# An eight-core vision tower: the constants set inside the patch stage, and its weights loaded in six parts

**Profiler page.** How to read it: one execution, slowest core, us unless ns; L and a number is a source line. 1 busy time by engine, 2 the same in 40 slices (tenths; PEclk the granted TensorE clock), 3 DMA queues, 4 the chain that set the end, 5 groups by cost and what they waited for, 6 DMA issues and landing times. The chain is left out here.

```text
span 987.1 us, 17006 instructions; the slowest of 8 cores (973.9 to 987.1 us)
## 1 busy us (share of the span) xinstructions
PE 783.6 (79%) x5386; PEld 679.2 (69%) x5386; DVE 719.7 (73%) x1709; ACT 551.6 (56%) x1722; POOL 402.5 (41%) x409
## 2 busy tenths in 40 slices
PE   3856768767678987888888888888888888888856
PEld 3645657657667766877777777777777767777745
DVE  1363324231177899799999999999999999999931
ACT  2132232223355668476677866778757786677721
POOL 1000000010034455466655666556655566555630
PEclk9856857665657799678887788878978797887865
DMA  7203223300000101020110101201101011000010
GB/s 180 87 1 112 67 58 100 101 1 1 1 0 1 58 2 58 1 58 6 55 59 1 58 13 47 59 2 58 35 25 59 1 59 31 29 1 1 1 35 5
DMA packets 17265, 37.67 MB, mean 38 GB/s; under 512 B 4407, under 2 KB 11088, under 8 KB 16952
## 3 DMA queue, kind: packets, MB, share of 16 engines
q1 hardware_dynamic: 17176, 36.59, 13.1%
HBM read 36.47 MB, written 0.11 MB: 37 GB/s over the span
## 5 line engine op out<-in xcount | busy, mean ns | idle before, releaser
L1771 POOL TENSOR_TENSOR m_hid<-m_hid,m_rows 128x432 f32<-128x432 f32 x256 | 279.8, 1098 | 272.7 <-DVE m_hid L1784 212.5
L1805 PE MATMUL ps<-m_hid,ident 128*128 128x216 f32 x1024 | 308.9, 441 | 2.2 <-POOL m_hid L1771 2.0
L1784 DVE TENSOR_TENSOR_SCAN m_hid<-m_decay,ps 128x432 f32<-128x432 f32 x256 | 261.2, 1041 | 0.9 <-ACT m_decay L1720 0.6
L1805 PEld LDWEIGHTS ps<-m_hid,ident 128*128 128x128 f32 x1024 | 220.7, 239 | 8.2 <-POOL m_hid L1771 3.9
L1720 ACT ACTIVATE m_decay<-m_dt,m_a_neg 128x70 f32<-128x70 f32 x768 | 196.8, 340 | 0.0
L1762 DVE TENSOR_TENSOR ps<-m_dtu,ps 128x432 f32<-128x432 f32 x256 | 150.8, 601 | 1.1
L1733 POOL TENSOR_TENSOR m_exponent<-m_dt,m_a_neg 128x432 f32<-128x432 f32 x128 | 116.4, 919 | 18.4 <-DVE m_dt L1667 18.4
L1692 PE MATMUL ps<-m_parts,m_pick 96*128 96x72 bf16 x1024 | 81.3, 225 | 45.4 <-DVE m_parts L1628 35.2
L1692 PEld LDWEIGHTS ps<-m_parts,m_pick 96*128 96x128 bf16 x1024 | 68.5, 118 | 68.1 <-DVE m_parts L1628 39.6
L1539 ACT ACTIVATE m_eu<-m_eu 128x216 f32<-128x216 f32 x32 | 12.3, 383 | 110.1 <-DVE m_eu L1530 110.1
L1745 ACT ACTIVATE m_decay<-m_exponent 128x420 f32<-128x420 f32 x128 | 69.0, 539 | 4.4 <-POOL m_exponent L1733 4.3
(11 more groups left out here) (279 smaller groups left out, 1158.9 us busy)
## 6 DMA issues: line engine op xcount, KB each, us to landing
m_w_in<-in_m_w_in SPq DMA_DIRECT2D x16, 576.0 KB
m_w_scan<-in_m_w_scan SPq DMA_DIRECT2D x16, 313.5 KB
m_w_mid<-in_m_w_mid SPq DMA_DIRECT2D x16, 223.5 KB
m_diag_d<-in_m_diag_d SPq DMA_DIRECT2D x16, 192.0 KB
moe_w<-in_moe_w SPq DMA_DIRECT2D x2, 1344.0 KB, 10.0
f_w<-in_f_w SPq DMA_DIRECT2D x4, 576.0 KB, 5.3
m_w_dt<-in_m_w_dt SPq DMA_DIRECT2D x16, 73.5 KB
f_w<-in_f_w SPq DMA_DIRECT2D x2, 384.0 KB
```

The costliest lines, as they stand in the source:

```text
L1771: pool.tensor_tensor(mine, mine, spread(rows[:, s % 2, unit, :]), ALU.mult).then_inc(sem["pool_read"], 1)
L1784: dve.tensor_tensor_scan(unit_of(hid, s, unit).rearrange("p n j t -> p (n j t)"), unit_of(decay, s, unit).rearrange("p n j t -> p (n j t)" ...
L1805: last = pe.matmul(ps[:, Y_BANK, :JW], ident[:, :], hid[:, s % 2, n, :, :].rearrange("p j t -> p (j t)"), start=False, stop=unit == SUM_OR ...
```

**Timings so far.**

| what | value |
|---|---|
| three runs, median (lowest to highest) | 983.28 us (982.63 to 988.53) |
| profiled execution, its own time / span of its slowest core | 988.91 / 987.1 us |
| spans of the 8 cores | 973.9 to 987.1 us |
| their mean granted TensorE clock | 0.781 (core of 973.9 us) to 0.773 (core of 987.1 us) |
| PE, DVE, ACT, POOL busy, share of the span | 79%, 73%, 56%, 41% |
| granted clock, 17.9 to 24.0 us / 24.0 to 29.2 us | 0.73 / 0.50 |
| matmuls of the second token norm, 4 of 96x4 outputs, 21.93 us | 0.80 us together |
| bytes before the attention weights: patches / token gain / patch weights | 432 / 108 / 576 KB |
| masks; attention weights; table of the router (its last load) | 243 KB; 4 x 576 KB; 672 KB |

**Reference program.**

```
def _patchify(x):                       # (b, 3, 96, 96) -> (b, 36, 768)
    ...
def _rmsnorm2d(x, weight):
    ms = jnp.mean(jnp.square(x), axis=(-2, -1), keepdims=True)
    return x * jax.lax.rsqrt(ms + EPS) * weight

p = _rmsnorm2d(_patchify(x), g1)        # g1: 36 x 768
y = p @ W.T + b                         # W: 192 x 768
h = _rmsnorm2d(y, g2)                   # g2: 36 x 192
# then attention (the first one with a mask that leaves out the diagonal),
# experts, local attention, FFN, rotary attention, selected block,
# 16 Mamba layers, experts
```

**Patch.** The constants' block is gone. Its work stands in the patch block: GpSimd sets the constants ahead of its gains, ScalarE converts the identity behind its six squares and the masks behind its last root. A slice of the weights, 768 bytes of each partition, is now loaded right behind each slice of the patches, in place of two halves of 2,304 bytes for each partition, and TensorE waits for each slice. The masks are loaded between the patch block's own loads and those of the attention.

```diff
         masks = sb(ctx, "masks", [TW, 4, 3 * TW], BF16)
-        with ExitStack() as st:
-            masks_f = sb(st, "masks_f", [TW, 4, 3 * TW])
-            identity_made = S("identity_made")
-            with nc.Block() as block:
-                @block.sync
-                def _(sp):
-                    sp.dma_start(masks_f[:, :, :], a["masks"]).then_inc(loaded("const").counted(16), 16)
-
-                @block.gpsimd
-                def _(pool):
-                    pool.memset(ident[:, :], 0.0).then_inc(identity_made.sem, 1)
-                    pool.memset(eps[:, 0:1], LN_EPS)
...
-                @block.scalar
-                def _(act):
-                    act.wait_ge(identity_made.sem, identity_made.at(2))
-                    act.activation(ident_bf[:, :], ident[:TW, :TW], ACT.Copy)
-                    act.wait_ge(loaded("const").sem, loaded("const").total)
-                    act.activation(masks[:, :, :], masks_f[:, :, :], ACT.Copy)
...
                             sp.dma_start(pT[:, k, :], a["patches"][:, k, :]).then_inc(loaded(f"patches{k}").counted(16), 16)
                             if k == 0:
                                 sp.dma_start(g1[:, :, :], a["tok_g1"]).then_inc(loaded("tok_gain").counted(16), 16)
-                        for half in range(2):
-                            ks = slice(3 * half, 3 * half + 3)
-                            sp.dma_start(wt[:, ks, :], a["tok_w"][:, ks, :]).then_inc(loaded(f"tok_w{half}").counted(16), 16)
+                            sp.dma_start(wt[:, k, :], a["tok_w"][:, k, :]).then_inc(loaded(f"tok_w{k}").counted(16), 16)
                         for tile, src in ((bt[:, :], a["tok_b"]), (g2[:, :, :], a["tok_g2"])):
                             sp.dma_start(tile, src).then_inc(loaded("tok").counted(16), 16)
+                        sp.dma_start(masks_f[:, :, :], a["masks"]).then_inc(loaded("const").counted(16), 16)
                         for group, pairs in held["l0_attention"][1] + held["l0_ffn"][1]:
...
+                        act.wait_ge(identity_made.sem, identity_made.at(2))
+                        act.activation(ident_bf[:, :], ident[:TW, :TW], ACT.Copy)
+                        act.wait_ge(constants_set.sem, constants_set.at(3))
                         act.wait_ge(ms_made.sem, ms_made.at(1))
...
                         act.activation(s2[:, :], ps[:CP, 7, :B], ACT.Sqrt, bias=eps[:CP, 1:2],
                                        scale=1.0 / N).then_inc(root.sem, 1)
+                        act.wait_ge(loaded("const").sem, loaded("const").total)
+                        act.activation(masks[:, :, :], masks_f[:, :, :], ACT.Copy)
 
                     @block.gpsimd
                     def _(pool):
+                        pool.memset(ones_mean[:, :], 1.0 / C).then_inc(constants_set.sem, 1)
...
+                        pool.memset(ident[:, :], 0.0).then_inc(identity_made.sem, 1)
+                        pool.memset(ones_row[:, :], 1.0)
+                        pool.wait_ge(identity_made.sem, identity_made.at(1))
+                        pool.affine_select(out=ident[:, :], in_=ident[:, :], compare_op=ALU.not_equal, fill=1.0,
+                                           base=0, pattern=[[-1, 128]], channel_multiplier=1).then_inc(identity_made.sem, 1)
                         pool.wait_ge(loaded("tok_gain").sem, loaded("tok_gain").total)
...
-                            pe.wait_ge(loaded(f"tok_w{k // 3}").sem, loaded(f"tok_w{k // 3}").total)
+                            pe.wait_ge(loaded(f"tok_w{k}").sem, loaded(f"tok_w{k}").total)
                             pe.wait_ge(gained.sem, gained.at(k + 1))
...
+                        pe.wait_ge(constants_set.sem, constants_set.at(1))
                         pe.wait_ge(summed.sem, summed.at(1))
```

More of the change, by code:

```diff
@@ L654, in patch_embedding @@
                 s2 = sb(st, "tok_s2", [CP, B])
+                masks_f = sb(st, "masks_f", [TW, 4, 3 * TW])
+                identity_made, constants_set = S("identity_made"), S("constants_set")
                 squared, gained, summed, ms_made, root, inv = (S("tok_squared"), S("tok_gained"), S("tok_summed"),
@@ L687, in _ @@
                                        scale=1.0 / N).then_inc(root.sem, 1)
+                        act.wait_ge(loaded("const").sem, loaded("const").total)
+                        act.activation(masks[:, :, :], masks_f[:, :, :], ACT.Copy)
                     @block.gpsimd
                     def _(pool):
+                        pool.memset(ones_mean[:, :], 1.0 / C).then_inc(constants_set.sem, 1)
+                        pool.memset(eps[:, 0:1], LN_EPS).then_inc(constants_set.sem, 1)
+                        pool.memset(eps[:, 1:2], TOK_EPS).then_inc(constants_set.sem, 1)
+                        pool.memset(ident[:, :], 0.0).then_inc(identity_made.sem, 1)
[3 more added lines that the diff above has]
+                                           base=0, pattern=[[-1, 128]], channel_multiplier=1).then_inc(identity_made.sem, 1)
                         pool.wait_ge(loaded("tok_gain").sem, loaded("tok_gain").total)
```

**After the run.** Faster: a run takes 0.58% less time than it did.

| | before | after |
|---|---|---|
| median (lowest to highest), 22 runs each | 983.62 us (981.24 to 1000.12) | 978.60 us (977.44 to 996.33) |
| ratio of after to before | | 0.9942, 95% interval 0.9921 to 0.9963 |
| profiled execution: span of its slowest core | 987.1 us | 982.7 us |
| spans of its 8 cores | 973.9 to 987.1 us | 966.8 to 982.7 us |

The ratio stands for 5.7 us of 983.6 (3.6 to 7.8), and the medians lie 5.0 us apart.

A forecast was written before the change was run, and what follows sets the result against it. The prediction took the first 29 us to wait for transfers, with the attention's loads as next limit and compute bounding the rest. It summed 983.3 - 5.6 = 977.7 us, with a range of 973.8 to 981.8 us.

The forecast's parts named there:

- all patch loads come 4.24 us earlier: Kernel start: without the constants' block the first patch load issues at about 0.75 us, not 4.99, and all patch loads follow.
- the last slice is there near 10.4 us: First loads: patches, gain and weights, 1.14 MB at 142 GB/s, take 8.0 us, with 2 us to the first arrival.
- TensorE works meanwhile: Patch block: TensorE works while loads still come in, leaving one slice of products, 0.9 us, behind the last slice.
- the later end of the means: First norm: the later end claimed for its means, 13.7 us, with the means at about 2.2 us.
- the forecast's early end: First norm: the early end claimed for its means, 12.4 us, with the means at 1.1 us.
- the allowance for a lower clock: First norm: its means take about 2.2 us instead of 1.1 if TensorE is at its lower clock then.
- the serial chain behind is left alone: Behind the first norm's means, which ended at 19.06 us: a serial chain that the change does not touch.
- the attention's loads are the next limit, near 23 us: Ahead of the first attention: its group of loads, issued only some 2 us earlier, lands near 23 us, allowing 6 us.
- the masks cost nothing on the path: Patch block: the masks' conversion moves onto otherwise idle time; ScalarE ends it about when VectorE ends the block.
- what follows keeps its length: Behind the attention's loads: the rest is bound by compute and keeps its length.
- the loads' limit: Ahead of the first attention: the landing of its loads, put near 23 us, allows a saving of 6 us.

**Why the prediction was right, and which terms were off.**

The forecast was 977.7 us, 5.6 us less than before; measured were 978.60 us and a ratio of 0.9942, 5.7 us (3.6 to 7.8).

**The cause.** The kernel is faster because the first attention starts 5.20 us earlier: its first product comes at 24.39 us, on the mean of the eight cores, where before it came at 29.59. The whole change needs nothing behind it to explain its time: when the changed kernel was started later by six memsets (5.2 us), so that its attention began at 29.39 us, it took 984.07 us, ratio to before 0.9989 (0.9971 to 1.0008), and the mean span of its cores was 977.60 us against 977.30 before; with twelve, attention at 34.74 us, it took 988.83 us. The 5.20 us are 7.07 us by which the means of the first norm end earlier (19.48 to 12.41 us), less 1.42 us in the chain between them and the attention's norm, less 0.45 us ahead of the attention (the way from its norm to its first product grew from 3.83 to 4.28 us).

**That all patch loads come 4.24 us earlier, was right for the first alone.** It went out at 0.75 us instead of 4.99, but the last of the six, with the weights' loads between them, at 5.91 instead of near 7.7. The sum didn't rest on this, as it counted bytes from the first load. Folding in the constants' block alone, with the weights still in two halves, put the attention 2.67 us earlier and gave 980.63 us, ratio 0.9944 (0.9917 to 0.9972).

**That the last slice is there near 10.4 us, and that TensorE works meanwhile, was right.** The terms given for it don't quite make this number (0.75 us for the first issue, 2 to the first arrival and 8.0 of transfer are 10.75), nor those given for the later end of the means (10.4 + 0.9 + 2.2 is 13.5, not 13.7). On core 1 the last weight load of the products waits for its slice until 10.54 us; the means end at 12.21 us there and at 12.41 on the mean of the cores. The forecast had 12.4 to 13.7, as it left open that the means run at the lower clock. They took 1.10 us, the same as before, and the granted clock of the stretch was 1.00, the upper of the two levels. So the forecast's early end was met, and the saving up to this point was under-sized: 5.4 to 6.7 us were forecast, 7.07 came on the mean. What was too small is the allowance for a lower clock, which didn't come, and the mark of before, read on one core at 19.06 us where the mean of the eight is 19.48. Splitting the weights alone, with the constants' block kept, put the end of the first norm's means 2.03 us earlier, but the attention only 1.60: 980.83 us, ratio 0.9972 (0.9945 to 1.0).

**That the serial chain behind is left alone, was wrong.** From the end of the means to the attention's norm it took 6.28 us before and 7.70 after. ScalarE's root needs another table, whose load takes 1.28 us. Before, ScalarE had a single wait ahead of the root, and the load went ahead of it: it ran at 11.40 us, while TensorE still worked. The change puts a wait for the constants beside the wait for the means. The trace then puts the wait for the means on the table load itself ("2.29 <-PE ps", idle time that ends with TensorE's means), and the load doesn't begin before 12.30 us. With only the wait for the constants moved ahead of the identity's copy, the load ran at 10.66 us and the chain took 6.32 us again. The trace of the kernel before could have raised the question: an ACT_TABLE_LOAD that ends in idle time is a cost held back by the order of waits, and the diff adds a wait just there. The Trainium skill, ScalarE: Activation LUTs, section "What ACT_TABLE_LOAD costs", gives 1283 ns for the load and 1380 ns more for a drain. The trace agrees on the first (1.28 us); of the second it shows nothing here, as the root begins 1.39 us behind the end of the means, load included.

**That the attention's loads are the next limit, near 23 us, was right in the mark, and on three cores of eight.** The last one landed at 23.41 us on the mean, and three of eight cores waited for it, one of them to 26.41 us. On the mean of the cores this cost the 0.45 us by which the way from the norm to the first product grew; on the other five the norm ended last, as before. What it didn't see is that the end of the layer norm's block depends on SyncE too: on single cores of two variants, issues of 1.5 and 1.6 us instead of 0.4 held the block open past the norm.

**That the masks cost nothing on the path, was right.** On core 1 their conversion ends at 18.34 us and VectorE's last operation of the block at 18.29. Loading them behind the attention's weights, on top of the freed table load, gave 977.98 us, ratio 0.9934 (0.9911 to 0.9958), not told apart from 978.41 us without it.

**That what follows keeps its length, held for the whole change and not in general.** With the constants' block folded in and the weights left in halves, the mean span of a core was 971.39 us, 6.6 less than the 977.95 before, though the attention started only 2.67 us earlier; with the split alone it was 974.20, 3.7 less, for 1.60. The whole change stands at 972.13. So the times don't show clear of noise that the split is worth anything on top of the fold (978.60 and 980.63 us, but ratios to before of 0.9942 and 0.9944), though with it the attention starts 2.53 us earlier. From 160 us to the first exponential of the Mamba layers the granted clock was 0.630 with the fold alone and 0.594 with the whole change, on the mean of the cores of one execution each.

**How the sum held.** It held in part by luck. Two terms were off in opposite directions: more was saved ahead of the means (7.07 us, where the middle of the forecast was 6.0), and 1.4 us were given back in the chain, nearly all of it to the table load, which stood in no term. Together they left the attention's norm 5.65 us earlier; the loads then took 0.45 us, and 5.20 remained. The forecast's 5.6 stands below the 6 us that it gave to the loads' limit, with no term of its own for the difference.

**What stays open.** How much the freed table load is worth in time: it moved the attention by 0.51 us, and the times (978.41 and 978.60 us, ratios 0.9932 and 0.9942) don't resolve that. Nor is it shown what sets the length of the part behind the attention's start, which differs by some 4 us between variants, or why single issues of SyncE take four times their usual length; no run isolated either.

**What to carry to other kernels.**

Where a kernel begins with a wait for memory, as this one does, moving its first loads up brings the first compute forward, until the next group of loads lands last: read that landing (issue plus time to landing) before adding up what is saved. How much of it the whole kernel keeps has to be measured, by putting the same start back by a delay, and on the mean span of the cores as well as on the slowest: here one variant gained 6.6 us for 2.67. When a wait is added on ScalarE next to a change of function, look where the table load ends up: leave only one wait between the last function of the old table and the first of the new, and put the others ahead of an earlier instruction. A block that all engines leave together ends with its slowest member, which may be the engine that only issues loads.

**What the runs showed of the hardware.**

The spans of the cores fall into two groups some 8 us apart: of 216 spans of the kernel before, from 27 executions, 53 lie between 972 and 974 us and 61 between 980 and 982, but only 14 between 976 and 978. Two cores of one execution show where such a difference can arise. In the kernel before, cores 6 and 2 reach the same operation of the first Mamba layer at 294.00 and 294.05 us, and then part. That operation and two windows, first of core 6 and then of core 2 (columns as above):

```profile
294.00 0.38 ACT L1539 ACTIVATE m_eu<-m_eu 128x216 f32<-128x216 f32 x1 [3.58 <-DVE m_eu L1530]
```

```profile
288.00:310.00 22.00, 19.66 (x117) 17.77 (x117) 17.25 (x41) 14.40 (x47) 9.77 (x11) 0.69 0.00 1
310.00:332.00 22.00, 18.92 (x148) 16.23 (x147) 21.76 (x49) 15.31 (x53) 14.35 (x15) 0.92 0.04 6
```

```profile
294.05 0.38 ACT L1539 ACTIVATE m_eu<-m_eu 128x216 f32<-128x216 f32 x1 [3.58 <-DVE m_eu L1530]
```

```profile
288.00:310.00 22.00, 18.27 (x107) 16.53 (x107) 17.44 (x41) 14.63 (x47) 10.26 (x11) 0.73 0.01 1
310.00:332.00 22.00, 20.87 (x112) 19.22 (x112) 15.62 (x39) 9.37 (x30) 8.98 (x10) 0.59 0.00 1
```

From 310 to 332 us core 6 was granted 0.92 and did 148 products, core 2 was granted 0.59 and did 112. Both had run with TensorE busy 0.83 to 0.89 of the stretch before it. The next load of Mamba weights goes out at 330.13 us on the one and at 336.51 on the other, a lead of 6.4 us that is 6.3 at the end: their spans are 973.9 and 980.2 us. Why the one core was granted more isn't shown. So one core, or even the slowest core of one execution, can't show a gain of 5 us; eight cores and many runs can.

In the stretch of after in which the rows of 576 and 768 bytes arrived (4.9 to 12.7 us, with the masks and the first attention weights behind them) core 1 moved 183 GB/s with the DMA engines busy 0.89 of it, and in the next one, of long rows, 270 GB/s with 1.00: 206 against 270 GB/s for the same busy share. From 3.0 to 7.7 us, before the masks are issued, the eight cores moved 149 to 164 GB/s at a busy share of 0.71 to 0.81, and from 12.7 to 17.9 us 229 to 270 GB/s at 0.99 to 1.04. The Trainium skill, DMA: Bandwidth & Descriptors, section "Specifications", names 512 bytes as the least size for full rate; rows somewhat above it fell short of that here, by these windows. No run changed the row length by itself, and the short rows were also issued in smaller pieces (72 and 96 KB, one every 0.47 us), so that the rows are the reason isn't shown.
